# Last stage of a gated cross-attention block: attention and feed-forward interleaved, or in two phases

## What was changed

The weights of `tail` come in transposed from the host (`rwT`, `wq1T`, `wg1T`, `wo1T`, `f1T`, `f2T`), so all weight transposes and their copies go, also the router's in `experts`. `half_bg` and `b2_bc` are loaded and scaled in `experts`; the factor 0.5 of `wo` moves into the division, 1/127 into the maximum, and `tanh(g_ffn[1])` into the output's scale and into `b2`, which GpSimd adds to `x` ahead of time.

The hardware loop becomes two unrolled loops on every engine: the linear attention of all eight sequences, then the feed-forward of all eight. The hidden layer's projection goes in four chunks of 512 columns through three PSUM banks; the two token tiles of a sequence are half a step apart. The layer norm of the hidden layer is now one VectorE pass (subtract, multiply), a GpSimd pass for gamma, and for beta a GpSimd pass (tile 0) or a VectorE pass (tile 1).

```diff
+    xw_bank, qn_bank, gn_bank = bank(0), bank(1), bank(2)
+    yT_bank, y_bank = bank(0, KT * S // 2).bitcast(BF16), bank(3, D)
+    hT_bank = bank(7).bitcast(BF16)
...
@@ tensor
                 def turn_x(b):
                     pe.wait_ge(l_xn, b + 1)
+                    if b > 0:
+                        pe.wait_ge(x3_done, b)
...
+                def widen(b, c):
+                    n, g = c // HCH, CH * b + c
+                    if c == 0:
+                        pe.wait_ge(yqT_copied, b + 1)
+                    if g >= RING:
+                        pe.wait_ge(biased, g - RING + 1)
+                    for kt in range(KT):
+                        mm = pe.matmul(bank(4 + g % RING), yqT[:, kt * S + n * P:kt * S + (n + 1) * P],
+                                       f1[:, kt, (c % HCH) * BANK:(c % HCH + 1) * BANK], start=(kt == 0), stop=(kt == KT - 1))
+                    mm.then_inc(h_ready, 1)
...
+                for i in range(B + 3):
+                    if live(i - 2):
+                        turn_x(i - 2)
+                        project_query(i - 2)
+                        project_gate(i - 2)
+                        attend(i - 2)
+                        turn_attended(i - 2)
+                        project_out(i - 2)
+                for i in range(B + 3):
+                    if live(i - 3):
+                        narrow(i - 3, 0)
+                    if live(i - 1):
+                        widen(i - 1, 1)
+                    if live(i - 3):
+                        turn_h(i - 3, 1)
+                        narrow(i - 3, 1)
+                    if live(i - 1):
+                        widen(i - 1, 2)
+                        widen(i - 1, 3)
+                    if live(i - 2):
+                        turn_h(i - 2, 0)
+                    if live(i):
+                        turn_y(i)
+                        widen(i, 0)
...
@@ scalar
+                for i in range(B + 3):
+                    if live(i - 3):
+                        tanh(i - 3)
+                    if live(i - 2):
+                        copy_x(i - 2)
+                        exps(i - 2)
+                for i in range(B + 3):
+                    if live(i - 1):
+                        round_y(i - 1)
+                    if live(i - 3):
+                        copy_h(i - 3, 0)
+                    if live(i - 1):
+                        copy_y(i - 1)
+                    if live(i - 2):
                         gelu(i - 2, 1)
+                    if live(i - 3):
+                        scale_h(i - 3, 1)
+                    if live(i - 2):
                         square(i - 2, 1)
+                    if live(i - 3):
+                        round_h(i - 3, 1)
+                    if live(i - 1):
+                        gelu(i - 1, 0)
+                    if live(i - 3):
+                        copy_h(i - 3, 1)
+                    if live(i - 1):
+                        square(i - 1, 0)
+                    if live(i - 2):
+                        scale_h(i - 2, 0)
+                        round_h(i - 2, 0)
...
@@ vector
+                def normalise_h(b, n):
+                    dve.wait_ge(h_rstd[n], 2 * b + 2)
+                    if b > 0:
+                        dve.wait_ge(hq_done[n], 2 * b)
+                    dve.tensor_scalar(hz[n][:, :], hf[n][:, :], neg_mean[n][:, 0:1], hrstd[n][:, 0:1], ALU.add, ALU.mult
+                                      ).then_inc(z_done[n], 1)
+
+                def shift_h(b, n):
+                    dve.wait_ge(gam_done[n], b + 1)
...
+                    dve.tensor_tensor(hz[n][:, :], hz[n][:, :], bet_bc[:, :], ALU.add).then_inc(bet_done[n], 1)
...
+                for i in range(B + 3):
+                    if live(i - 3):
+                        divide(i - 3)
+                        gate(i - 3)
+                        add_linear(i - 3)
+                    if live(i):
                         norm_stats(i)
+                    if live(i - 1):
+                        normalise(i - 1)
+                    if live(i - 2):
+                        feature_map(i - 2)
+                for i in range(B + 3):
+                    if live(i):
+                        feed_stats(i)
+                    if live(i - 2):
+                        mean(i - 2, 1)
+                    if live(i - 1):
+                        bias(i - 1, 0)
+                    if live(i - 3):
                         add_feed(i - 3, 0)
+                    if live(i - 1):
+                        bias(i - 1, 1)
+                    if live(i - 2):
+                        limit_h(i - 2, 0)
+                        normalise_h(i - 2, 1)
+                    if live(i - 1):
+                        mean(i - 1, 0)
+                    if live(i):
+                        scale_y(i)
+                    if live(i - 3):
                         add_feed(i - 3, 1)
+                    if live(i - 2):
+                        shift_h(i - 2, 1)
+                    if live(i - 1):
+                        normalise_h(i - 1, 0)
+                        bias(i - 1, 2)
+                        bias(i - 1, 3)
+                    if live(i - 2):
+                        limit_h(i - 2, 1)
...
@@ gpsimd
+                def gamma_h(b, n):
+                    pool.wait_ge(z_done[n], b + 1)
...
+                    pool.tensor_tensor(hz[n][:, :], hz[n][:, :], gam_bc[:, :], ALU.mult).then_inc(gam_done[n], 1)
...
+                for i in range(B + 3):
+                    if live(i):
                         norm_scale(i)
                         sequence_summary(i)
+                for i in range(B + 3):
+                    if live(i - 3):
+                        gamma_h(i - 3, 1)
+                    if live(i - 2):
                         hidden_scale(i - 2, 0)
+                        gamma_h(i - 2, 0)
+                        beta_h(i - 2, 0)
                         hidden_scale(i - 2, 1)
+                        add_bias(i - 2)
+                    if live(i):
+                        feed_scale(i)
```

More of the change, by code:

```diff
@@ L952, in _ @@
             def _(pe):
[L953 to L956, removed]
                 def turn(k):
@@ L1043, in _ @@
             def _(act):
-                act.wait_ge(rwT_ready, 1)
-                act.copy(rw[:, :, :].rearrange("p k e -> p (k e)"), bank(2, KT * E)).then_inc(rwT_copied, 1)
+                act.copy(w["eye_b"][:, :], eye[:, :])
                 for k in range(BLOCKS):
@@ L1288, in tail @@
         st = m.sb("t_st", [P, ST, 6], F32)
-        mv = m.sb("t_mv", [P, ST, 2], F32)
-        rstd = m.sb("t_rstd", [P, ST], F32)
+        mv = [m.sb(f"t_mv{i}", [P, ST, 2], F32) for i in range(2)]
+        rstd = [m.sb(f"t_rstd{i}", [P, ST], F32) for i in range(2)]
         yn = m.sb("yn", [P, ST, D], F32)
@@ L1351, in tail @@
         biased = m.sem("biased")
[L1352 to L1361, removed]
+        gelu_done = [m.sem(f"gelu_done{n}") for n in range(ST)]
+        h_mean = [m.sem(f"h_mean{n}") for n in range(ST)]
+        squared = [m.sem(f"squared{n}") for n in range(ST)]
+        h_rstd = [m.sem(f"h_rstd{n}") for n in range(ST)]
+        z_done = [m.sem(f"z_done{n}") for n in range(ST)]
+        gam_done = [m.sem(f"gam_done{n}") for n in range(ST)]
+        bet_done = [m.sem(f"bet_done{n}") for n in range(ST)]
+        h_step = [m.sem(f"h_step{n}") for n in range(ST)]
+        hq_done = [m.sem(f"hq_done{n}") for n in range(ST)]
+        hqT_ready = [m.sem(f"hqT_ready{n}") for n in range(ST)]
+        hqT_copied = [m.sem(f"hqT_copied{n}") for n in range(ST)]
+        y_ready = [m.sem(f"y_ready{n}") for n in range(ST)]
         x4_done = m.sem("x4_done")
@@ L1365, in x_tile, with live @@
         def x_tile(b, n):
-            return x_all[:, bass.ds(b * ST + n, 1), :].rearrange("p a d -> p (a d)")
+            return x_all[:, b * ST + n, :]
         def x_tiles(b):
[L1369 to L1380, removed]
+            return flat(x_all[:, b * ST:(b + 1) * ST, :])
+        def live(b):
+            return 0 <= b < B
         with nc.Block() as block:
@@ L1384, in _ @@
             def _(sp):
-                with sp.Fori(0, B) as b:
+                for i, (dst, src) in enumerate(((b1_bc, "L1_ffn_b1"), (gam_bc, "L1_ffn_gamma"), (bet_bc, "L1_ffn_beta"))):
+                    sp.dma_start(dst[:, :], rows_of(a[src])).then_inc(rows_in[i], 16)
+                for b in range(B):
                     sp.wait_ge(x4_done, ST * (b + 1))
-                    sp.dma_start(out[bass.ds(b, 1)].rearrange("b (n p) d -> p (b n) d", p=P),
-                                 x_all[:, bass.ds(b * ST, ST), :]).then_inc(sent, 16)
+                    sp.dma_start(out[b].rearrange("(n p) d -> p n d", p=P), x_all[:, b * ST:(b + 1) * ST, :]).then_inc(sent, 16)
                 sp.wait_ge(sent, 16 * B)
@@ L1419, in turn_x, with project, project_query, project_gate @@
                             c = kt * S + n * P
```

(143 more changed lines are left out.)

318 lines of the change are left out of this document (113 added, 205 removed).

## What the kernel has to compute

```python
def _L1_xattn_ref(query, kv, Wq, Wg, bg, Wkv, Wo):
    q = query @ Wq.T
    gate = jax.nn.sigmoid(query @ Wg.T + bg)
    ...
    q = _feature_map(...)            # where(x > 0, x + 1, exp(x))
    kv_summary = jnp.einsum('bhsd,bhse->bhde', k, v)
    k_sum = k.sum(axis=-2)
    z = 1.0 / (jnp.einsum('bhld,bhd->bhl', q, k_sum)[..., None] + EPS)
    attn = jnp.einsum('bhld,bhde->bhle', q, kv_summary) * z
    ...
    return attn * gate @ Wo.T

def _L1_ffn_ref(x, w1, b1, gamma, beta, w2, b2):
    # bitlinear: 8-bit activations by the row maximum, weights rounded to -1, 0, 1
    h = bitlinear(x, w1, b1)                     # 256 -> 1024
    h = jax.nn.gelu(h, approximate=False)
    h = layernorm(h, gamma, beta)
    return bitlinear(h, w2, b2)                  # 1024 -> 256

x = x + jnp.tanh(g_xattn[1]) * _L1_xattn_ref(_layernorm(x), ctx_2048, ...)
x = x + jnp.tanh(g_ffn[1]) * _L1_ffn_ref(_layernorm(x), ...)
```

## The kernel as it stood

| what | us |
|---|---|
| median of 3 runs (lowest, highest) | 1580.35 (1578.31, 1583.19) |
| the profiled execution: time, span | 1576.73, 1574.8 |
| last matmul of `experts`; first transpose of `tail` | 1327.44; 1330.77 |
| VectorE, 16 passes each over 128x1024: bias L1679, centre L1687, scale L1696, maximum L1698 | 20.5, 20.5, 20.5, 19.5 |
| VectorE, 16 each over 128x256: L1709, L1712 | 7.7, 7.8 |
| VectorE, input of the feed-forward: L1650, L1660, L1664, L1674 | 6.0, 5.8, 5.5, 4.9 |
| ScalarE, 16 each over 128x1024: gelu L1556, square L1562, rounding L1567 and L1569, copy L1573 | 16.9, 18.3, 18.4, 16.9, 16.2 |
| ScalarE, table loads at L1539 and L1556: 7 each, of 1283 ns | 9.0, 9.0 |
| GpSimd, 16 each of one column: L1788, L1790 | 10.7, 8.8 |

### One profiled run, no edit

How to read it: one execution, slowest core, us unless ns; L and a number is a source line. 1 busy time by engine, 2 the same in 40 slices (tenths; PEclk the granted TensorE clock), 3 DMA queues, 4 the chain that set the end, 5 groups by cost and what they waited for, 6 DMA issues and landing times. The chain is left out here.

```text
span 1574.8 us, 26191 instructions
## 1 busy us (share of the span) xinstructions
PE 1378.5 (88%) x9888; PEld 983.8 (62%) x9896; DVE 1014.8 (64%) x1810; ACT 842.9 (54%) x1176; POOL 439.0 (28%) x443
## 2 busy tenths in 40 slices
PE   3999999999999999999993699999799997666553
PEld 3747557476584764846642588888688886444432
DVE  4586695876958768587685444434545454587875
ACT  3493773947839468395591243433233333556664
POOL 1032121311213112221102154545345454111210
PEclk9999999999999999999996599999999999867775
DMA  7836819459095490863804364453252532000000
GB/s 209 285 143 195 298 43 290 161 170 322 16 297 181 136 336 22 275 218 95 307 2 141 91 150 113 96 129 81 71 140 70 140 71 82 2 13 7 7 14 14
DMA packets 112845, 213.80 MB, mean 136 GB/s; under 512 B 43368, under 2 KB 82192, under 8 KB 110704
## 3 DMA queue, kind: packets, MB, share of 16 engines
q1 hardware_dynamic: 111312, 208.21, 43.2%
q0 software_dynamic: 1440, 4.33, 0.9%
HBM read 147.20 MB, written 65.31 MB: 135 GB/s over the span
## 5 line engine op out<-in xcount | busy, mean ns | idle before, releaser
L572 ACT ACTIVATE probs<-ps 128x1024 f32<-128x1024 f32 (+1 forms) x416 | 413.9, 1027 | 33.1 <-PE ps L464 33.1
L719 DVE TENSOR_SCALAR probs<-probs,prob_max 128x1024 f32<-128x1024 f32 (+1 forms) x416 | 335.8, 821 | 70.0 <-ACT probs L572 64.5
L479 PE MATMUL ps<-probs,vaug 128*32 128x256 f32 (+1 forms) x3328 | 264.2, 391 | 8.9 <-DVE probs L719 8.6
L1197 DVE TENSOR_TENSOR hu<-sg,wb 128x512 f32<-128x512 f32 x96 | 99.4, 1035 | 203.8 <-ACT sg L1075 195.0
L464 PEld LDWEIGHTS ps<-qstk,kstk 64*128 64x128 f32 (+1 forms) x1664 | 120.1, 180 | 165.1 <-ACT probs L572 116.1
L464 PE MATMUL ps<-qstk,kstk 64*128 64x256 f32 (+1 forms) x1664 | 205.4, 327 | 2.5 <-ACT probs L572 2.5
L1242 POOL TENSOR_TENSOR h_lo<-hw,h_hi 128x512 fp32r<-128x512 f32 x96 | 125.4, 1307 | 223.8 <-ACT h_hi L1077 223.8
L1077 ACT CAST h_hi<-hw 128x512 fp32r<-128x512 f32 x96 | 59.6, 621 | 200.1 <-DVE hw L1201 200.1
L540 ACT ACTIVATE ek<-ps 128x256 f32<-128x256 f32 (+1 forms) x104 | 39.8, 383 | 162.2 <-PE ps L384 162.2
L992 PE MATMUL ps<-whi_d,h_hi 128*128 128x256 f32 x392 | 111.9, 285 | 6.2 <-POOL h_lo L1242 6.2
L479 PEld LDWEIGHTS ps<-probs,vaug 128*32 128x32 f32 (+1 forms) x3328 | 66.3, 108 | 72.1 <-DVE probs L719 21.9
(11 more groups left out here) (246 smaller groups left out, 2777.6 us busy)
## 6 DMA issues: line engine op xcount, KB each, us to landing
kstk<-kparts SPq DMA_DIRECT2D x16, 3202.0 KB, 11.9
kparts<-kpart SPq DMA_DIRECT2D x64, 400.5 KB, 5.4
kparts<-kpart SPq DMA_DIRECT2D x64, 400.0 KB, 5.9
wb<-wT_rows SPq DMA_DIRECT2D x34, 384.0 KB, 5.4
ctxT_raw<-ctxT SPq DMA_DIRECT2D x16, 800.5 KB, 8.3
ctx<-ctx SPq DMA_DIRECT2D x8, 1536.0 KB
wb<-wT_rows SPq DMA_DIRECT2D x34, 256.0 KB, 4.8
qstk<-qparts SPq DMA_DIRECT2D x16, 512.0 KB, 4.9
```

Source lines behind the costliest of these rows:

```text
L479: mm = pe.matmul(ps[32 * j:32 * j + 32, c:c + S], vaug[0:n, t, h * VW:h * VW + 32], probs[0:n, u % PROBS, COL[j]:COL[j] + S], start=(t == ...
L572: act.activation(probs[0:n, u % PROBS, :], ps[0:n, c:c + 2 * BANK], ACT.Exp).then_inc(exp_done, 1)
L719: dve.tensor_scalar(probs[0:n, u % PROBS, :], probs[0:n, u % PROBS, :], PROB_MIN, w["prob_max"][0:n, c:c + 1], ALU.max, ALU.min).then_inc( ...
L1197: dve.tensor_tensor(hu[:, :], sg[:, s % 2, :], wb[p][:, s // 2, (s % 2) * BLK:(s % 2 + 1) * BLK], ALU.mult).then_inc(weighted, 1)
```

## Timing with the edit

The kernel now needs 1.9% more time.

The changed kernel takes 1611.1 us (1607.41 to 1613.01), the kernel before 1580.53 us in the same comparison: a ratio of 1.019, with a 95% interval of 1.0165 to 1.0215. It is slower, by about 30.6 us; the forecast was 1586 us. The profiled execution of after has a span of 1611.0 us against 1574.8 us; that is 36.2 us, more than the medians differ, since the profiled execution of after was the slowest of its four.

The account below looks back on a forecast made before the run. Engine-to-engine chains, then three nearly full queues, set the pace: a first phase ending near 1441 us, plus 139.5 us for the second, gives 1580.5 us; with 5.5 us for median over span, 1586 us, range 1566 to 1606.

Parts of the forecast that it names:

- The old loop is a chain across engines, and the attention fills its waits: Last 240 us before the change: no engine full; neighbouring sequences' feed-forward and attention fill each other's waits in an engine-to-engine chain.
- The first phase runs as a serial chain of 13.1 us per sequence: Attention phase: 1.27, 5.82 and 5.85 us with three hand-overs make 13.1 us per sequence, 105 us for eight.
- Only some 2 us are lost to a slow clock, at the start of that phase: Attention phase: some 2 us added to its 105 us for a slow clock at the start.
- the 107 us forecast for it: Attention phase: 105 us for eight sequences plus some 2 us of slow clock, from near 1334 to near 1441 us.
- the 5.5 us added for the median above the profiled span: Whole kernel: 5.5 us by which the median time exceeds the profiled span, added to a span ending near 1580.5 us.
- The shared bank makes the next transpose wait for the residual add: Attention phase: the next sequence's transpose of x waits for the previous residual add, both using one bank; no separate size.
- The second phase takes 15.5 us per sequence and 31 us of latency, 139.5 us: Feed-forward phase: seven periods of 15.5 us and one sequence's own latency of 31 us make 139.5 us.
- three nearly full queues: Feed-forward phase, per sequence: VectorE about 14 us, ScalarE 12.8, GpSimd some 13, waiting for each other in order; hence 15.5 us.
- The way to the other side, a second phase at VectorE's bare 14 us: Feed-forward phase: queues mesh, period 14 us and latency 28 us, kernel 1572 us; chance of a faster kernel 0.33.

## Review

### Why the forecast had the right side and the wrong size

The main cause of the outcome: the two-phase order takes the attention out of the shade of the feed-forward and makes it a phase of 132.9 us, in which each sequence runs from end to end on its own, partly at TensorE's half clock; the half clock alone makes 27.5 us of it. In the interleaved loop before, the same attention cost about 42 us: with it left out that kernel took 1540.28 us instead of 1582.07 us. The feed-forward gained in its own phase (145 us, against 207 us for the feed-forward alone in the old loop), some 62 us, but the attention lost some 91 us (133 against 42). With the clock held up by idle matmuls in TensorE's waits the changed kernel took 1586.01 us, 0.2% above the kernel before: at full clock gain and loss nearly cancel, and the half clock makes the new order the slower one. That the loss lies in the first phase is shown by the run that kept both phases and only overlapped neighbouring sequences in the attention, with a second set of banks and a new order: 79.2 us for the phase, 1558.54 us in all, faster than the kernel before.

Point by point:

- *The old loop is a chain across engines, and the attention fills its waits: right.* No engine is full there (VectorE, the busiest, 170.39 of 240 us), and leaving the attention out saves 42 us, not 133 us.
- *The first phase runs as a serial chain of 13.1 us per sequence: right, for a TensorE at full clock.* With TensorE's waits filled by idle matmuls that keep the clock at 1.00, the period was 13.06 us and the phase 105.4 us; the forecast sum was 105 us. The changed kernel's own trace agrees: its eighth sequence runs at full clock for 10.13 us up to its output projection, and with 1.99 us for that projection and the 0.94 us wait behind it this makes 13.06 us, so the fillers added nothing to the chain.
- *Only some 2 us are lost to a slow clock, at the start of that phase: here the forecast failed.* In the trace of the kernel before, from which I took the chain, the matmuls ran at full speed, and I carried that speed through the phase. But there the projection of one sequence still followed another's output projection without a stop: the projection starts at 1352.07 us, right behind this line of the kernel before.

```profile
1350.24 1.99 PE L1456 MATMUL ps<-wo,at 128*128 128x256 f32 x8 [0.86 <-DVE at L1640]
```

The warning stood in the same trace: over the whole last stage the granted clock averaged 0.74, and 0.88 from 1340 to 1380 us, where the chain was taken. In the new order TensorE stops five times in each sequence, 0.68 to 1.53 us each time, and the granted clock averages 0.74 over the phase. Eight fp32 matmuls that take 1.99 us then take up to 3.78 us. Holding the clock up brought the kernel from 1611.1 to 1586.01 us: the term was 25 us to 28 us, not 2 us. That this run lands on the forecast 1586 us is partly luck. With the clock held, the first phase was 1.6 us shorter than the 107 us forecast for it, the second 5.9 us longer, and the 5.5 us added for the median above the profiled span were 1.6 us (0.1 us in the changed kernel).
- *The shared bank makes the next transpose wait for the residual add: right, and worth more than the wait itself.* The wait is 0.94 us per sequence; with a bank of its own for the transpose, and the same order, the phase took 112.0 us, 20.9 us less, and the kernel 1591.61 us. Only 6.7 us of this are waits (38.3 us became 31.6 us, the one at the start left out); the rest is the clock, which rose to 0.89: TensorE's busy time in the phase fell from 93.71 to 79.15 us for the same matmuls.
- *The second phase takes 15.5 us per sequence and 31 us of latency, 139.5 us: a little short.* It took 145.3 us, at 15.95 us per sequence, which leaves some 34 us of latency. Of the period 2 us are two VectorE instructions on the feed-forward's input that take 2.77 us instead of 0.73 us beside a GpSimd pass, which I had not in the sum. Moving the GpSimd passes for gamma and beta back to VectorE left the time where it was (1613.3 us). Nor were there three nearly full queues: in a period of 15.95 us VectorE was busy 14.68 us, ScalarE 11.65 us (12.8 in the sum, of which the rows of the table make only 10.8) and GpSimd 11.01 us (13 in the sum).
- *The way to the other side, a second phase at VectorE's bare 14 us: it did not come*; the period was 15.95 us.

What the runs leave open: the run that overlapped neighbouring sequences changed the banks and the order together, since the order needs the banks; the share of the order alone is not measured. That the attention cost 42 us in the old loop rests on one execution, whose loop also began 8.8 us late for bias rows that the attention had covered, and whose granted clock was 0.52 instead of 0.74; with the late start taken off the attention cost some 51 us, still far below 133 us. What brought the feed-forward from 207 to 145 us is not taken apart, and what the granted clock of 0.61 costs in the second phase is not measured.

### What to carry to other kernels

Before two interleaved parts are separated, measure what the part to be moved costs where it is: one that fills another's waits can be nearly free there (2.6 us per sequence here, once the loop ran), and as a phase of its own it pays its whole chain (13.06 us at full clock). If it is separated, overlap neighbouring items inside it in the same step, with a second set of banks, and read the granted clock of the new phase by itself. And when a sum takes matmul times from a stretch in which TensorE was kept busy, work it out a second time at half clock for a new order that leaves a wait behind every step.

### What the runs showed of the hardware

The granted clock was about 0.70 in most of the changed kernel's first phase, where after the start no wait of TensorE was longer than 1.53 us; there were five in a sequence, 4.91 us together. With idle matmuls in these waits, with at most 0.35 us of any of them left, the clock was 1.00 from the second sequence on. With neighbouring sequences overlapped and a single wait of 1.85 us in each 9.05 us, the matmuls stayed at the full rate. With the 0.94 us wait alone taken out the clock was 0.89.

A VectorE instruction can be drawn out to the length of a GpSimd pass that starts just before it. In the second phase the first of two tensor-scalar instructions over 128x256 takes up to 2444 ns, the usual one 410 ns; it runs beside a GpSimd pass of 2.36 us with two inputs, and with those passes moved away its longest was 415 ns. Not every VectorE instruction is held: a reduction over 128x1024 that began at 1496.25 us, beside a GpSimd pass from 1495.10 to 1497.45 us, took its usual 1.21 us. The Trainium skill names this (GPSIMD Engine Reference, "1. Specifications": GpSimd shares its SBUF interfaces with VectorE, with contention for VectorE instructions in a two-port mode or with two SBUF inputs); the trace agrees, with 2444 ns against 410 ns, though it does not show in which mode the instruction ran.
